# The first neighbour block made inside the linear layer

### What is the reference?

```python
# layer 0 (attention under the adjacency mask): x = x + att
h = jnp.maximum(_layernorm(x, axis=-1), 0.0)          # X
Ab = A > 0
keep = Ab & (jnp.cumsum(Ab.astype(jnp.int32), axis=1) <= 64)
cnt = keep.sum(axis=1, keepdims=True)
nb_mean = (keep @ X) / jnp.maximum(cnt, 1.0)
xj = leaky_relu(nb_mean @ W_nb.T + b_nb)
xi = leaky_relu(X @ W_line.T + b_line)
x = x + xi + jnp.where(cnt > 0, xj, 0)
```

### What does the change do?

Block 0's keep is made in `linear`: its edges in slots 25 to 28, its scan in four parts of 1024 columns in slots 26 to 29 (each part starts from the last count of the one before), the comparison in two halves in slots 30 and 31, and both transposes after them. Block 1's mask is loaded into the space of `att`, and its edges are written in the last two slots into the space of four rows of `x1`. For that some tensors are shared by the two stages, the last eight slots are written out instead of looped, and `lin` has one buffer instead of two and takes the place of `act_l`. `neighbours` starts with block 0's products and block 1's scan, and its loads begin with block 2.

```diff
+class Shared:
+        self.edge_0 = sb("edge_0", [P, N], BF16)
+        self.turned = sb("turned", [P, NB, P], BF16)
+        self.keep = sb("keep", [P, 2, N], BF16)
+        self.mask_0 = self.keep[:, 1, :]
+        self.mask_1 = self.keep[:, 0, :]
+        self.att = self.keep[:, 0, :].bitcast(F32).rearrange("p (a h d) -> p a h d", h=H, d=DH)
+        self.edge_1 = sb("edge_1", [P, N], BF16)
+        self.rows = self.edge_1[:, :].bitcast(F32).rearrange("p (r c) -> p r c", c=D)
...
 def linear(...)
+    E0 = NB - R + 1
+    SCAN = E0 + 1
+    KEPT = SCAN + EDGES
...
         def _(sp):
+            sp.wait_ge(s_x1, NB)
+            for r in range(TPB):
+                sp.dma_start(mask_1[QT * r:QT * r + QT, :].rearrange("i (a c) -> i a c", c=TW),
+                             mask_rows(mask_scr, 1)[r]).then_inc(s_m1, 16)
+            for half in range(2):
+                sp.wait_ge(s_keep, half + 1)
+                sp.dma_start_transpose(shared.turned[:, half * NB // 2:(half + 1) * NB // 2, :],
+                                       edge_0[:, half * N // 2:(half + 1) * N // 2]).then_inc(s_turned[half], 16)
             for t in range(NB - LAST - 1, NB):
                 store(t, t % R)
...
         def _(dve):
+            def block_0_scan(q):
+                cols = slice(q * EW, (q + 1) * EW)
+                dve.wait_ge(s_e0, q + 1)
+                counted = -float(KEEP)
+                if q > 0:
+                    dve.wait_ge(s_seen, q)
+                    dve.tensor_copy(part[:, q:q + 1], edge_0[:, q * EW - 1:q * EW]).then_inc(s_part, 1)
+                    dve.wait_ge(s_part, q)
+                    counted = part[:, q:q + 1]
+                dve.tensor_tensor_scan(edge_0[:, cols], edge_0[:, cols], edge_0[:, cols], counted, ALU.add, ALU.min)\
+                    .then_inc(s_seen, 1)
+            def block_0_kept(half):
...
+                cols = slice(half * N // 2, (half + 1) * N // 2)
+                dve.tensor_tensor(edge_0[:, cols], edge_0[:, cols], mask_0[:, cols], ALU.is_le).then_inc(s_keep, 1)
...
                     dve.scalar_tensor_tensor(shift, mv[:, b, 0:1], -1.0, rstd, ALU.mult, ALU.mult)\
                         .then_inc(s_scale, 1)
+                if isinstance(t, int) and SCAN <= t < KEPT:
+                    block_0_scan(t - SCAN)
+                if isinstance(t, int) and KEPT <= t < KEPT + 2:
+                    block_0_kept(t - KEPT)
                 u, r, b = t - LAST, (i - LAST) % R, (i - LAST) % 2
                 if has(u):
                     dve.wait_ge(s_yhi, u + 1)
...
         def _(act):
-                if not has(t):
-                    if t == NB:
-                        act.wait_ge(s_m0, 16 * TPB)
-                    for g in range(EDGES * (t - NB) // LAST, EDGES * (t - NB + 1) // LAST):
-                        edges(act, edge_0, mask_0, g).then_inc(s_e0, 1)
+                if isinstance(t, int) and E0 <= t < E0 + EDGES:
+                    act.wait_ge(s_m0, 16 * TPB)
+                    edges(act, edge_0, mask_0, t - E0).then_inc(s_e0, 1)
+                if isinstance(t, int) and t > NB:
+                    if t == NB + 1:
+                        act.wait_ge(s_m1, 16 * TPB)
...
+                    for g in range(2 * (t - NB - 1), 2 * (t - NB)):
+                        edges(act, edge_1, mask_1, g).then_inc(s_e1, 1)
...
 def neighbours(...)
         def _(sp):
-                if has(u):
+                if has(u) and not (isinstance(u, int) and u == 0):
                     for half in range(2):
                         sp.wait_ge(s_keep, 2 * u + half + 1)
...
         def _(act):
-                    if has(t) and not (isinstance(t, int) and t == 0):
-                        if g == 0:
-                            act.wait_ge(s_mask[i], 16 * TPB * (p + 1))
+                    if has(t) and not (isinstance(t, int) and t < 2):
+                        order = ((), (), (0, 1), (2, 3)) if isinstance(t, int) and t == 2 else ((0, 1), (2,), (3,), ())
+                        if order[g] and order[g][0] == 0:
+                            act.wait_ge(s_mask[i], 16 * TPB * p)
                             ge(act, s_keep, 2 * t - 2)
...
         def _(pool):
-                    pool.wait_ge(s_keep, 2 * t + 2)
-                    passed(pool, s_pool_passed)
+                    if not isinstance(t, int) or t > 1:
+                        pool.wait_ge(s_keep, 2 * t + 2)
+                        passed(pool, s_pool_passed)
                     load(t + 2, i)
-            for t in range(2):
-                load(t, t)
```

More of the change, by code:

```diff
@@ L747, in mask_rows, with __init__, sb @@
     return mask_scr[bass.ds(t, 1)].rearrange("o (a i) (j c) -> j (o i) a c", a=RANGES, c=TW)
+class Shared:
+    def __init__(self, nc, ctx):
+        def sb(name, shape, dt):
+            return ctx.enter_context(nc.sbuf_tensor(name, shape, dt))
+        self.y_hi = sb("y_hi", [P, NB, D], FR)
+        self.y_lo = sb("y_lo", [P, NB, D], FR)
+        self.edge_0 = sb("edge_0", [P, N], BF16)
[6 more added lines that the diff above has]
+        self.rows = self.edge_1[:, :].bitcast(F32).rearrange("p (r c) -> p r c", c=D)
+        self.total = sb("total", [P, 2, 1], F32)
+        self.count = sb("count", [P, 2, 3], F32)
 def aggregate(nc, ctx, x, mask_scr, weights, biases, att_scr, acc_scr, out):
-    y_hi = ctx.enter_context(nc.sbuf_tensor("y_hi", [P, NB, D], FR))
-    y_lo = ctx.enter_context(nc.sbuf_tensor("y_lo", [P, NB, D], FR))
-    edge_0 = ctx.enter_context(nc.sbuf_tensor("edge_0", [P, N], BF16))
+    shared = Shared(nc, ctx)
     with ExitStack() as phase:
-        linear(nc, phase, x, weights, biases[:, 1, :], att_scr, acc_scr, y_hi, y_lo, mask_scr, edge_0)
+        linear(nc, phase, shared, x, weights, biases[:, 1, :], att_scr, acc_scr, mask_scr)
     with ExitStack() as phase:
-        neighbours(nc, phase, mask_scr, weights, biases[:, 0, :], acc_scr, y_hi, y_lo, edge_0, out)
+        neighbours(nc, phase, shared, mask_scr, weights, biases[:, 0, :], acc_scr, out)
 EDGES = 4
@@ L768, in edges, with linear @@
     return act.activation(dst[:, cols], mask[:, cols], ACT.Copy, scale=-1.0 / NEG_STORED, bias=1.0)
-def linear(nc, ctx, x, weights, b_line, att_scr, acc_scr, y_hi, y_lo, mask_scr, edge_0):
+def linear(nc, ctx, shared, x, weights, b_line, att_scr, acc_scr, mask_scr):
     def sb(name, shape, dt=F32):
@@ L783, in linear @@
     A = 4
-    x1 = sb("x1", [P, R, D])
-    att = sb("att", [P, A, H, DH])
+    y_hi, y_lo, att = shared.y_hi, shared.y_lo, shared.att
+    more_rows = sb("more_rows", [P, R // 2, D])
+    x1 = [(shared.rows, more_rows)[r // (R // 2)][:, r % (R // 2), :] for r in range(R)]
+    edge_0, edge_1, mask_0, mask_1 = shared.edge_0, shared.edge_1, shared.mask_0, shared.mask_1
+    total, count = shared.total, shared.count
     ident = sb("ident1", [P, P])
@@ L790, in linear @@
     hn = sb("hn", [P, 2, D])
-    mask_0 = sb("mask_0", [P, N], BF16)
     ht = sb("ht", [P, 2, KB, P])
-    lin = sb("lin", [P, 2, D])
-    act_l = sb("act_l", [P, 2, D])
+    lin = sb("lin", [P, D])
+    part = sb("part", [P, EDGES])
     psums = ctx.enter_context(nc.psum_tensor("pl", [P, 6, D], F32))
     p_t, p_y, p_l = (psums[:, 2 * k:2 * k + 2, :] for k in range(3))
-    s_id, s_m0, s_e0, s_x1, s_bn, s_ag, s_var, s_std, s_ln, s_scale, s_h, s_t, s_ht, s_yl, s_yhi, s_ylo, s_lb, s_lk, s_acc = (
-        sem(k) for k in ("id", "m0", "e0", "x1", "bn", "ag", "var", "std", "ln", "scale", "h", "t", "ht", "yl", "yhi",
+    s_id, s_m0, s_m1, s_e0, s_e1, s_part, s_seen, s_tot, s_keep, s_cnt, s_ind, s_rc, s_x1, s_bn, s_ag, s_var, s_std, s_ln, s_scale, s_h, s_t, s_ht, s_yl, s_yhi, s_ylo, s_lb, s_lk, s_acc = (
+        sem(k) for k in ("id", "m0", "m1", "e0", "e1", "part", "seen", "tot", "keep", "cnt", "ind", "rc", "x1", "bn", "ag", "var", "std", "ln", "scale", "h", "t", "ht", "yl", "yhi",
                          "ylo", "lb", "lk", "acc"))
@@ L803, in linear @@
     s_st = [sem(f"st{b}") for b in range(R)]
+    s_turned = [sem(f"turned{half}") for half in range(2)]
     AHEAD = 2
     LAST = 3
+    E0 = NB - R + 1
+    SCAN = E0 + 1
+    KEPT = SCAN + EDGES
     def slots(eng, slot):
@@ L809, in slots @@
             slot(i, i)
-        with eng.Fori(1, NB // R) as p:
+        with eng.Fori(1, NB // R - 1) as p:
             for i in range(R):
                 slot(R * p + i, i)
+        for i in range(R):
+            slot(NB - R + i, i)
         for i in range(LAST):
@@ L825, in load_x @@
             def load_x(t, r):
-                sp.dma_start(x1[:, r, :], x_rows[bass.ds(t, 1)].rearrange("o p c -> (o p) c"))\
+                sp.dma_start(x1[r], x_rows[bass.ds(t, 1)].rearrange("o p c -> (o p) c"))\
                     .then_inc(s_xld[r], 16)
@@ L834, in store @@
                 sp.wait_ge(s_acc, t + 1)
-                sp.dma_start(acc_scr[bass.ds(t, 1)].rearrange("o p c -> (o p) c"), x1[:, r, :])\
+                sp.dma_start(acc_scr[bass.ds(t, 1)].rearrange("o p c -> (o p) c"), x1[r])\
```

(76 more changed lines are left out.)

### What did one profiled run look like?

The page is one execution under the profiler, slowest core; times in us unless marked ns, Lnnn a source line. Parts: engine busy times, 40 slices in busy tenths (PEclk is TensorE's granted clock), DMA queues, the critical chain, the costliest instruction groups (busy, mean ns, idle before and its releaser), DMA issues. The chain is left out here.

```text
span 3183.8 us, 89444 instructions
## 1 busy us (share of the span) xinstructions
PE 3004.6 (94%) x30464; PEld 1555.5 (49%) x30464; DVE 2846.0 (89%) x4696; ACT 1896.6 (60%) x3128; POOL 1156.6 (36%) x5680
## 2 busy tenths in 40 slices
PE   3788899999999999999999999999997996999999
PEld 2233344444444444444444444444444442788887
DVE  5799999999999999999999999999995665899996
ACT  4455566666666666666666666666663222555553
POOL 1566644444444444444444434444441000111110
PEclk7899999999999999999999999999998998999999
DMA  9999954334443443343343434343332342888885
GB/s 266 233 209 207 208 188 158 131 132 159 136 137 122 162 137 135 129 146 133 130 158 132 135 127 158 132 136 136 135 105 72 106 115 74 178 178 183 179 181 123
DMA packets 361557, 477.65 MB, mean 150 GB/s; under 512 B 233552, under 2 KB 274512, under 8 KB 331600
## 3 DMA queue, kind: packets, MB, share of 16 engines
q1 hardware_dynamic: 280016, 389.61, 39.0%
q0 software_dynamic: 81280, 84.10, 14.4%
HBM read 406.32 MB, written 67.11 MB: 149 GB/s over the span
## 5 line engine op out<-in xcount | busy, mean ns | idle before, releaser
L535 ACT ACTIVATE pr<-pr,nmax 128x1024 f32<-128x1024 f32 x1024 | 1168.3, 1142 | 780.5 <-POOL nmax L655 780.5
L734 DVE CUSTOM_DVE_ANT_0 pr<-ps,mask 128x1024 f32<-128x1024 f32 x1024 | 1194.8, 1197 | 25.2 <-PE ps L393 25.1
L393 PE MATMUL ps<-k_st,q_st 64*32 64x512 f32 x16384 | 1035.0, 603 | 69.0 <-DVE cmax L734 48.5
L492 DVE STREAM_TRANSPOSE pr<-pr 128x768 f32<-128x768 f32 x1024 | 985.2, 962 | 1.6 <-ACT pr L535 1.6
L446 PE MATMUL po<-pr,v_st 128*64 128x256 f32 x6144 | 746.0, 385 | 4.8 <-DVE pr L492 4.8
L650 POOL COPY laid<-cmax 32x2 f32<-32x2 f32 x2048 | 359.9, 176 | 870.8 <-DVE cmax L734 798.1
L393 PEld LDWEIGHTS ps<-k_st,q_st 64*32 64x32 f32 x16384 | 241.4, 106 | 594.3 <-issue 593.1
L446 PEld LDWEIGHTS po<-pr,v_st 128*64 128x64 f32 x6144 | 411.2, 137 | 216.7 <-issue 31.9
L655 POOL COPY nmax<-top 32x2 f32<-32x2 f32 x2048 | 386.6, 189 | 242.7 <-DVE top L495 180.0
L1146 PE MATMUL p_o<-y_hi,keep_t 128*128 128x512 f32 x1024 | 400.4, 391 | 35.0 <-ACT keep_t L1104 35.0
L1146 PE MATMUL p_o<-y_lo,keep_t 128*128 128x512 f32 x1024 | 399.8, 390 | 0.0
(11 more groups left out here) (76 smaller groups left out, 1759.0 us busy)
## 6 DMA issues: line engine op xcount, KB each, us to landing
mask<-mask_scr SPq DMA_DIRECT2D x224, 1024.0 KB, 5.2
weights<-in_adj POOLq DMA_DIRECT2D x128, 256.0 KB, 10.7
mask_scr<-mask SPq DMA_DIRECT2D x64, 512.0 KB, 7.3
weights<-mask_scr POOLq DMA_DIRECT2D x128, 256.0 KB, 6.1
q_st<-q_scr SPq DMA_DIRECT2D x256, 64.0 KB, 4.5
q_scr<-qt SPq DMA_DIRECT2D x32, 256.0 KB, 5.6
k_st<-in_x2t POOLq DMA_DIRECT2D x16, 512.0 KB, 9.5
v_st<-in_v POOLq DMA_DIRECT2D x8, 1024.0 KB, 12.3
```

The lines of the kernel that those rows point to most:

```text
L393: last = pe.matmul(ps[QT * r:QT * r + QT, m, half, :], q_st[dims, a, QT * j:QT * j + QT], c.k_st[e][dims, r, :], start=True, stop=True)
L492: dve.transpose(columns, columns).then_inc(s_xt, 1)
L535: act.activation(pr[a][:, j, :], pr[a][:, j, :], ACT.Exp, bias=nmax[:, (k - 1) % 2, m:m + 1], accum_out=rsum[:, a, j:j + 1]).then_inc(s_ex ...
L734: return dve.tensor_tensor_reduce(out=out, in0=scores, in1=mask, scale=1.0, scalar=LOWEST, op0=ALU.add, op1=ALU.max, accum_out=top)
```

### How long did it take before?

| what | value |
|---|---|
| median of 3 runs | 3185.31 us (3183.47 to 3185.67) |
| the profiled execution's own time | 3185.55 us |
| its span in the profile | 3183.8 us |
| PE / DVE / ACT / POOL busy | 94% / 89% / 60% / 36% |
| PE p_o L1146 in the chain that ended last | 15% of the span |

### What was expected?

The prediction took TensorE's product stream to bound the end, which moves with its start. 27.4 us from earlier products plus 1.5 of clock minus 2 in the linear layer gave 27: 3185.3 becomes 3158.0 us, range 3154.0 to 3165.0.

### What happened to the run time?

New time over old: 0.997, so close to no change.

The changed kernel took 3177.5 us (median of 12 runs, 3173.5 to 3181.3) beside 3185.5 for the kernel before (12 runs, 3179.0 to 3196.4): a ratio of 0.997, with a 95% interval of 0.9959 to 0.9982. About 8 us came where 27 were forecast. The profiled execution has a span of 3176.1 us instead of 3183.8.

A forecast was written before the change was run, and what follows sets the result against it.

The forecast's parts named there:

- The start of the products: Handover from linear layer to aggregation: first product at about 2683.8 us instead of 2706.48, only the keep_t copy remaining there.
- The price in the linear layer: Linear layer: four slots, each with a quarter of the scan, become 0.5 us longer, together 2 us.
- The rate of the products: Aggregation: TensorE hardly pauses once started, so the end moves with the start; 16 products take 3.6 us.
- The second pause: Block 0, after its first group: group 1 follows at once, saving 4.78 us of idle and some 1.5 of low clock.
- block 1's scan and transposes are ready when block 0's products end: Start of the aggregation: they should end about then, after some 16 us, so they cost little.

### Why was the prediction wrong?

The change gained 8 us where 27 were forecast. The main cause lies outside the order of work that the prediction argued about: the neighbour products became 3% slower, 13.7 us over the 2048 of them, because keep_t, the operand that TensorE loads as weights, had moved by 64 bytes in SBUF. Two small tensors that the stages now share are allocated ahead of it. The second cause is a pause of TensorE that the prediction counted as saved and that came back two blocks later.

**The start of the products: right.** The forecast was a first product 22.7 us sooner, at 2683.8, delayed by 2 through the longer slots of the linear layer. In the trace it came at 2680.87, where the stages ahead had ended 3.6 us sooner in that execution. From the last y_lo to the first product it is 6.70 us instead of 29.59, since mask load, scan, comparison and transposes are out of that stretch.

**The price in the linear layer: right in kind, smaller in sum.** A slot with a quarter of the scan and its carry was forecast 0.5 longer. It takes 7.98 us, beside 7.48 for a written-out slot without the scan. The whole stage grew by 0.8 and not by 2, as the last eight slots are no longer looped and a looped slot takes 7.60.

**The rate of the products: the step that failed.** The prediction says that the end moves with the start of the products. That needs the products to come at the old rate, 16 in 3.6 us (178 in 40 us), and the sum has no term for another. In the changed kernel it is 173 in 40 us, one each 0.2333 us instead of 0.2267, which over 2048 products is 13.7 us. That the place in memory does this is shown from both sides. The kernel before with 64 unused bytes ahead of keep_t and nothing else altered took 3199.9 instead of 3185.7 us, with 173 products in 40 us. The changed kernel with keep_t, and all that lies behind it, put back at the addresses of the kernel before took 3162.5 instead of 3177.5, with 178. So this step is worth 15.0 of the 19.5 us between the forecast of 3158.0 and the measured time. By the traces, with the stages ahead left out, 22.9 us of the 27 are missing: the rate took 13.7 and the pause 10.5, and the start came 1.4 better than forecast. That 3162.5 lies within the forecast range of 3154 to 3165 is in part luck: 5.5 of the 24.4 us between its trace and that of the kernel before come from the stages ahead, and a pause of 7.20 us that wasn't forecast is in it. The cause stood in the change itself: `total` and `count` take 64 bytes of each partition and are allocated before `keep_t`, and the prediction has no step on where a tensor lies.

The Trainium skill, page "TensorE: Matmul & The Clock Gate", section "Back-to-back issue gap", gives N/2.4 + 2.5 ns for an isolated matmul at the full clock, an estimate of 0.216 us for 512 columns, and 0.131 us for a sustained stream. These traces agree with neither: they show 0.2267 and 0.2333 at a granted clock of 1.00, and the measurement decides.

**The second pause: forecast to vanish, the other step that failed.** The prediction counted 4.78 us of idle and 1.5 of low clock as saved, because block 0's second group of 16 products follows its first at once. That is so in block 0. But block 2 has a pause of 7.41 us instead, and behind it the granted clock is low a second time (0.53 from 2724 to 2730 us, where it was 1.00 before the pause). So 6.3 us that were counted as saved turned into 4.2 us lost: 2.6 of idle more than the kernel before has, and some 1.6 of low clock. Early products drain the few blocks that are ready, while the pipeline behind them (mask load, edges, scan, comparison, transposes) isn't quicker than before. ScalarE runs in program order, so block 2's copies stood behind block 4's edges, which waited 10.72 us for a mask. With those edges put behind the copies the pause fell to 3.50 and 1.03 us, and the copies waited for block 2's second transpose. That one was issued half a microsecond behind the start of a mask load and landed after 16.8 us in the changed kernel. With two mask loads also held until the transposes had landed, and keep_t at its old address, it landed in 4.7 us, and the pause reappeared a block later, at 6.26 us. The prediction asked only whether block 1's scan and transposes are ready when block 0's products end, which held, and stopped there.

The Trainium skill, page "Trainium Kernel Development and Optimization", section "Key Constraints", says that DMAs issued from the SP and POOL queues run on the same 16 DMA engines and interleave. The trace agrees: the transposes go out from SP and the mask loads from POOL, and either is late beside the other. Where they met, the second transpose took 16.8 us and the load's four parts 9.0 (median); held apart, 4.7 and 5.2.

**What stays open.** keep_t was tried at three places. At byte 209024 of the partition a product comes every 0.2267 us; at 209088 it is 0.2333, and at 209152 it is 0.2323 in one kernel and 0.2333 in another. At 209024 its distance from y_hi and y_lo (which start at 36992 and 102528) is a whole multiple of 8192 bytes. Whether that distance counts, its remainder by some smaller number, or the address itself, was not tried. No order of the work without a pause was found.

### What carries over to other kernels?

When a change moves allocations, compare the addresses of TensorE's operands before and after, and the spacing of the matmuls by their starts or by their count in a stretch: here the durations (0.39 us) and the busy share (all of 40 us) were the same in the slower stream. Two small tensors ahead of an operand that a long stream of matmuls reads cost this kernel some 14 us; behind it they cost nothing that was seen. And a gain at the head of a pipeline has to be followed until its steady state, block by block, since the first stage that isn't quicker takes part of it back.

### What did the runs show of the hardware?

- The spacing of matmuls with 512 moving columns and a new 128x128 weight load each depends on where the weights lie in SBUF: 0.2267 or 0.2333 us at a granted clock of 1.00, to the end of the kernel, with 64 bytes between the two.
- A transpose that was issued shortly behind the start of a mask load of 1 MB landed late. In the changed kernel those issued 0.50, 0.11 and 3.3 us behind one took 16.8, 10.9 and 7.2 us, while the median of its transposes is 4.5. From 2754 to 2830 us each block has one that is issued about 1.6 us ahead of a load, and it landed in 4.3 us (once 6.7). That the order decides is read from these rows; no run changed it alone.
- A slot of the linear layer without the scan took 7.60 us inside the hardware loop (7.8 at a turn of the loop), and 7.44 to 7.52 written out behind it.
